# A Mamba block with a routed FFN: the last C product moves to VectorE, the last batch is routed ahead of all FFN tiles, the tiles run in three phases, and each B product stands ahead of the C sum

## The chip, the cores and the metric

The kernel runs on one core of one Trainium2 chip, in fp32. The metric is the device time of one execution in microseconds (us). Before the change the median of 3 runs is 590.0 us (589.59 to 590.13).

## What is computed

x is (8, 512, 128): 8 batches of 512 tokens with 128 channels. A Mamba (selective scan) block works on each batch, and then each token goes to one of 8 experts. Cut to what matters:

```python
xz = x @ W_in.T;  x_in, z = split(xz)                 # 256 inner channels
x_conv = silu(depthwise_conv4(x_in) + conv_b)
ssm_in = x_conv @ W_xproj.T                           # 1 dt, 16 B, 16 C per token
delta = softplus(dt_raw @ W_dt.T + b_dt)
h = exp(delta * A) * h + delta * B_ssm * x_conv       # scan over 512 tokens, 16 states
y = sum over states of h * C  +  x_conv * D
x = layernorm(x + (y * silu(z)) @ W_out.T)
top1 = argmax(x @ Wr);  w_top1 = softmax(top 2 logits)[0]
out = layernorm(x + w_top1 * (gelu(x @ W1[top1]) @ W2[top1]))
```

## The kernel before

It is written engine by engine: each engine has one program in a fixed order, and semaphores tie them together.

**The scan stage** takes the batches one after the other, and a batch in 16 units (a unit is 2 states of one half of the channels). In this text U, scan, C product and Y followed by a number belong to that unit of a batch. For each unit:

- ScalarE makes the decays (L983).
- TensorE makes the B product U, 16 matmuls into one of two PSUM buffers (`make_ub`, L629; rows L646). A buffer is written again once the scan of the unit before has read it: U11 waits for scan 9.
- VectorE runs two scans, one for each state (`scan`, rows L1223). Its output lies in one of 4 buffers `hs`.
- GpSimd multiplies by C (`times_c`, L1532, rows L1538) into one of 4 buffers `hc`. The C product of unit n waits for the C sum Y of unit n-4, which frees its buffer.
- TensorE adds the result up, turned round, in PSUM (`y_sum`, L650; rows L664). It lags 4 units behind (`YLAG`), and for units 0 and 1 it first puts in the skip term (L659), which waits until ScalarE has copied out the sums of the batch before (`copy_y`, L966).

TensorE's order in one unit is set by `slot` (L716): first Y of unit i-4, then U of unit i+1, then a share of the work that prepares the next batches (dt, B and C rows, z, convolution, output projection). In slot 8 (`GATE_AT`) it first turns y of the batch before (`turn_y`, L674), which VectorE then gates (L1230). U10 waits for that gate. Between the scans VectorE also does the four steps of the logarithm after units 4 to 7 (L1206, 128x1024), and after unit 8 `delta` (L1212).

**The end of the scan stage.** The last batch (b = 7) has its own body. Its last C product frees the last hs; then y is turned, gated and projected, normalized (`norm` on GpSimd, L1548, then ScalarE L995), and its tokens are routed. Routing runs in three parts (`PARTS`): batches 0 to 3, 4 to 6, and 7. For each part TensorE turns the tokens and makes logits (L804, L811), VectorE chooses the expert, TensorE ranks (L821), VectorE works out a slot for each token, and GpSimd scatters 128 tokens at a time to DRAM, sorted by expert (`rows_out`, rows L1597). `norm` stands on GpSimd between these scatters.

**The FFN stage** takes 39 tiles of 128 sorted tokens (`NSL`). A table made by VectorE (`first_table`, `second_table`) says which expert and which rows each has. Tiles 0 to 7 are tiles that are full with the first part alone; tiles 8 to 38 need all tokens. For each tile SP loads the rows into one of 8 buffers (`load_tile`, L531), TensorE turns them (L829), ScalarE copies them and the expert's W1 (L1124, L1119), TensorE multiplies (up, L842), ScalarE applies Gelu (L1129), TensorE multiplies by W2 (down, L851), VectorE adds the residual and takes statistics (L1442 to L1454), GpSimd takes the root (L1616) and scatters the result (L1607). SP also writes 8 blocks of zeros behind the experts' tokens (`pad`, L537) before tile 8 is loaded. The routing of the last batch, with its `norm`, is written between tiles 0 to 3 (`chain`, on TensorE L871, ScalarE L1148 and VectorE L1464), and so is the second table.

## Time and profile before

| | us |
|---|---|
| median of 3 runs | 590.0 |
| the profiled execution, its own time | 589.0 |
| its span, first to last instruction | 587.2 |

| engine | busy us | share |
|---|---|---|
| TensorE (PE) | 517.0 | 88% |
| weight loads (PEld) | 416.4 | 71% |
| VectorE (DVE) | 461.4 | 79% |
| ScalarE (ACT) | 392.8 | 67% |
| GpSimd (POOL) | 448.1 | 76% |

Shares are averages over stages with different limits. In the page's 40 slices TensorE shows a 9 from slice 5 to slice 25; slices 30 to 35 show 7, 6, 6, 3, 7, 6, and three nines follow. A busy figure counts an instruction from start to end; the idle time before an instruction stands with what ended it.

### The profile page before, as it was taken

What the parts mean: (1) busy time and instruction counts of PE and PEld (TensorE: products, weight loads), DVE (VectorE), ACT (ScalarE), POOL (GpSimd) and SP (SyncE); (2) the same over time, 40 slices, a digit from 0 to 9 for tenths busy, and PEclk for the clock granted to TensorE, in tenths of its full rate; (3) what the DMA queues carried; (4) which work ended last, traced back from release to release, by engine and by line L of the source; (5) the groups of instructions that cost most, each with busy time, mean ns of one, the idle gap of its engine ahead of it and who ended that gap; (6) DMA issues with size and microseconds to landing.
All of it is one profiled execution on the core that took longest, in us unless ns stands there. A gap on an engine that the chain in (4) does not pass through costs nothing. (4 is left out here: it accounts for less than half of the span.)

```text
span 587.2 us, 12445 instructions
## 1 busy us (share of the span) xinstructions
PE 517.0 (88%) x4513; PEld 416.4 (71%) x4513; DVE 461.4 (79%) x749; ACT 392.8 (67%) x626; POOL 448.1 (76%) x291
## 2 busy tenths in 40 slices
PE   6868999999999999999999999799976637699980
PEld 3446787787778777777867787688865637599980
DVE  4778798988998898899889888998899417456670
ACT  4899598488848967884897588587430336377730
POOL 5266987888887988898898879889857774457773
PEclk9999999999999999999999999999978559699995
DMA  6622433524642623424342434434224121222210
GB/s 219 201 110 76 145 129 141 148 91 158 242 142 93 207 94 136 157 93 133 127 144 78 147 117 150 148 126 147 107 73 153 50 74 55 74 67 65 72 44 5
DMA packets 35261, 69.59 MB, mean 119 GB/s; under 512 B 13550, under 2 KB 21106, under 8 KB 33024
## 3 DMA queue, kind: packets, MB, share of 16 engines
q1 hardware_dynamic: 32928, 64.55, 33.3%
q0 software_dynamic: 2272, 4.24, 2.2%
q8 instruction: 37, 0.61, 0.4%
q14 instruction: 24, 0.20, 0.1%
HBM read 60.85 MB, written 8.37 MB: 118 GB/s over the span
## 5 line engine op out<-in xcount | busy, mean ns | idle before, releaser
L1538 POOL TENSOR_TENSOR hc<-hs,csb 128x1024 f32<-128x1024 f32 x128 | 323.4, 2539 | 72.1 <-DVE hs L1223 51.2
L1223 DVE TENSOR_TENSOR_SCAN hs<-da,UB 128x512 f32<-128x512 f32 x256 | 293.3, 1200 | 42.1 <-PE UB L646 42.1
L983 ACT ACTIVATE da<-delta,A 128x512 f32<-128x512 f32 x256 | 172.1, 717 | 44.9 <-DVE hs L1223 44.8
L646 PE MATMUL UB<-diagb,uT 64*128 64x128 f32 x2048 | 155.9, 291 | 5.7 <-DVE hs L1223 5.7
L646 PEld LDWEIGHTS UB<-diagb,uT 64*128 64x128 f32 x2048 | 130.4, 189 | 28.6 <-issue 18.6
L664 PE MATMUL Y<-ident,hc 128*128 128x128 f32 x1024 | 136.3, 277 | 0.4 <-POOL hc L1538 0.4
L664 PEld LDWEIGHTS Y<-ident,hc 128*128 128x128 f32 x1024 | 116.8, 142 | 25.6 <-issue 17.5
L1607 POOL DMA_INDIRECT out_dram<-hs,num x39 | 39.1, 1002 | 11.0 <-issue 9.0
L851 PE MATMUL Y<-w_sb,da 128*128 x312 | 42.5, 283 | 3.0 <-DVE hs L1442 3.0
L948 ACT ACTIVATE sq<-ex,logp 128x1024 f32<-128x1024 f32 x32 | 36.5, 1148 | 12.5 <-DVE sq L1206 12.3
L842 PE MATMUL UB<-hs,da 128*128 128x128 f32 x312 | 44.0, 287 | 0.0
L1442 DVE SCALAR_TENSOR_TENSOR hs<-Y,hs 128x128 f32<-128x128 f32 x39 | 13.7, 350 | 38.4 <-PE Y L851 37.7
L1597 POOL DMA_INDIRECT sorted_tokens<-x,slot x32 | 31.2, 975 | 15.2 <-issue 15.0
L851 PEld LDWEIGHTS Y<-w_sb,da 128*128 128x128 f32 x312 | 39.3, 199 | 3.3 <-issue 3.2
L842 PEld LDWEIGHTS UB<-hs,da 128*128 128x128 f32 x312 | 40.7, 204 | 0.3 <-ACT da L1119 0.2
L1129 ACT ACTIVATE da<-UB 128x512 f32<-128x512 f32 x39 | 23.3, 597 | 18.3 <-PE UB L842 18.0
L1206 DVE SCALAR_TENSOR_TENSOR sq<-sq 128x1024 f32<-128x1024 f32 x24 | 28.8, 1201 | 0.3
L995 ACT ACTIVATE x<-rs,shifts,rstd 128x128 f32<-128x128 f32 x32 | 13.1, 482 | 21.0 <-POOL shifts L1559 21.0
L1119 ACT COPY da<-diagb 128x512 f32 x39 | 24.1, 619 | 4.4 <-DVE rows L1378 2.5
L1616 POOL TENSOR_TENSOR rs<-ve,half_neg 128x2 f32<-128x2 f32 (+2 forms) x17 | 13.2, 776 | 15.9 <-DVE ve L1454 15.9
L576 PE MATMUL CB<-x,wconv 128*128 128x512 f32 x48 | 23.8, 618 | 0.0
L576 PE MATMUL PJ<-x,wconv 128*128 128x512 f32 x48 | 23.8, 618 | 0.0
(203 smaller groups left out, 579.7 us busy)
## 6 DMA issues: line engine op xcount, KB each, us to landing
csb<-C_rows SPq DMA_DIRECT2D x64, 512.0 KB, 3.7
diagb<-B_diagonals SPq DMA_DIRECT2D x15, 1024.0 KB, 6.6
hs<-sorted_tokens SPq DMA_DIRECT2D x39, 65.0 KB, 1.9
B_diagonals<-sz SPq DMA_DIRECT2D x2, 1024.0 KB, 6.2
xtok<-in_x SPq DMA_DIRECT2D x8, 256.0 KB, 3.0
w_sb<-in_w SPq DMA_DIRECT2D x1, 2048.0 KB, 9.3
diagb<-in_w SPq DMA_DIRECT2D x1, 2048.0 KB, 8.0
x<-in_xT SPq DMA_DIRECT2D x1, 1536.0 KB, 8.6
```

Source lines behind the costliest of these rows:

```text
L576: last = nc.tensor.matmul(bank, wconv[:, h, k, :], xflat[:, bass.ds(b.n * XS + k, L)], start=(k == 0), stop=(k == KC - 1))
L646: last = nc.tensor.matmul(token_rows(b.buffer(i), r, j), uT[rows, b.par, j, h, :], diagb[rows, g, j, :, at:at + 2], start=True, stop=True)
L664: last = nc.tensor.matmul(Y[:, h, j * P:(j + 1) * P], hc[:, i % NB4, a, j * P:(j + 1) * P], ident[:, :], is_transpose=True, start=False, s ...
L842: last = nc.tensor.matmul(hidden(j)[:, c * P:(c + 1) * P], w1_tile[:, j.s, c * P:(c + 1) * P], xsT[:, j.s, :], start=True, stop=True)
L851: last = nc.tensor.matmul(Y[:, j.k % 2, 0:DM], hidT[:, j.s, c * P:(c + 1) * P], w2_sb[:, c * DM:][:, bass.ds(e, DM)], start=(c == 0), stop ...
L948: nc.scalar.activation(sq[:, i % NSQ, :, :], ex[:, :, :], ACT.Square, bias=logp[:, i:i + 1]).then_inc(s_sq, 1)
L983: nc.scalar.activation(da[:, i % NB4, a, :], delta[:, b.par, h, :], ACT.Exp, scale=A[:, h, 2 * p + a:2 * p + a + 1]).then_inc(s_a, 1)
L1206: nc.vector.scalar_tensor_tensor(sq[:, i % NSQ, :, :], sq[:, i % NSQ, :, :], LOG_PQ[i][1], before, ALU.add, ALU.mult).then_inc(s_lg, 1)
L1223: nc.vector.tensor_tensor_scan(hs[:, i % NB4, a, :], da[:, i % NB4, a, :], UB[b.buffer(i)][:, :, :, a].rearrange("p j t -> p (j t)"), 0.0, ...
L1538: nc.gpsimd.tensor_tensor(hc[:, i % NB4, :, :], hs[:, i % NB4, :, :], csb[:, p % NCB, :, :], ALU.mult).then_inc(s_hc, 1)
L1597: nc.gpsimd.indirect_dma_start(xs_d, bass.IndirectOffsetOnAxis(ap=slot[:, t:t + 1], axis=0), x1[:, t, :], None).then_inc(s_sc[part], 16)
L1607: nc.gpsimd.indirect_dma_start(out, bass.IndirectOffsetOnAxis(ap=num[:, n % NRES:n % NRES + 1], axis=0), res[:, n % NRES, :], None, bounds ...
```

## The change

Four things change.

1. `slot` issues U of unit i+1 ahead of Y of unit i-4. Only slot 8 keeps its Y ahead, since it stands beside `turn_y`.
2. The last C product of batch 7 (unit 15) is done by VectorE (`last_times_c`), not by GpSimd; TensorE waits for it on a semaphore of its own. GpSimd's two `norm` of batches 6 and 7 stand ahead of scatters 2 and 13, before ahead of scatters 2 and 14. y of batch 7 is turned before the tokens of batch 6 are, and `first_table` comes after the gate.
3. The routing of batch 7 (turn, logits, ranks; normalize, copy, exp; choose, place, weigh) stands ahead of tile 0 on all engines.
4. The tiles run in phases of 8, 12 and 19. Tiles 8 to 19 are tiles full with the first two parts of the tokens and need only their scatters (28 of 32). SP writes the zeros after the load of tile 15. There are three tables; the third is made in pieces between tiles 0 to 5, before the second stood in one piece after tile 2. TensorE and ScalarE go from tile 8 to tile 38 without a break.

```diff
-CHAIN_TURN = 1
-CHAIN_LOGITS = 2
-CHAIN_RANK = 3
-POOL_LAST_NORM = 14
+POOL_NORM_TILES = (2, 13)
...
-FIRST = 8
+PHASES = (0, 8, 20, NSL)
+FIRST = PHASES[1]
@@ SP
-            sp.wait_ge(s_sc[0], 16 * (PARTS[0][1] - PARTS[0][0]))
-            for j in range(FIRST):
-                load_tile(Tile(j))
-            sp.wait_ge(s_cnt, 1)
-            for e in range(NE):
-                pad(e)
-            sp.wait_ge(s_tab, 2)
+            for part in range(2):
+                sp.wait_ge(s_tab, part + 1)
+                sp.wait_ge(s_sc[part], 16 * (PARTS[part][1] - PARTS[part][0]))
+                for j in range(*PHASES[part:part + 2]):
+                    load_tile(Tile(j))
+                    if j == 2 * RING - 1:
+                        sp.wait_ge(s_cnt, 1)
+                        for e in range(NE):
+                            pad(e)
+            sp.wait_ge(s_tab, 3)
             sp.wait_ge(s_zf, 16)
             sp.wait_ge(s_pad, 16 * NE)
-            for part in range(1, len(PARTS)):
-                sp.wait_ge(s_sc[part], 16 * (PARTS[part][1] - PARTS[part][0]))
-            for j in range(FIRST, NSL):
+            sp.wait_ge(s_sc[2], 16 * (PARTS[2][1] - PARTS[2][0]))
+            for j in range(*PHASES[2:4]):
                 load_tile(Tile(j))
@@ TensorE, slot
                     y_sum(b, i - YLAG)
+                if i + 1 < NU:
+                    make_ub(b, i + 1)
+                elif more:
+                    make_ub(b.step(1), 0)
                 if i >= YLAG:
                     if i != GATE_AT:
                         y_sum(b, i - YLAG)
                 elif not b.first:
                     y_sum(b.step(-1), i - YLAG + NU)
-                if i + 1 < NU:
-                    make_ub(b, i + 1)
-                elif more:
-                    make_ub(b.step(1), 0)
@@ TensorE, end of the last batch
                 for i in range(NU - YLAG, NU):
                     y_sum(b, i)
-                    if i == NU - 2:
-                        pe.wait_ge(s_h, 2 * B * NU - 2)
-                        turn_tokens(EG, ub_bank(0, 0))
+                pe.wait_ge(s_h, 2 * B * NU)
+                turn_y(b, 1)
+                turn_tokens(EG, ub_bank(0, 0))
                 logits(EG)
-                turn_y(b, 1)
                 out_proj(b, PJ)
                 ranks(1, CB)
+                pe.wait_ge(s_oa, B)
+                turn_tokens(NG - 1, PJ)
+                logits(NG - 1, PJ)
+                ranks(2, PJ)
@@ ScalarE, tiles
-            tiles(0, FIRST, chain)
+            for n in range(STAGE):
+                copy_w1(Tile(n))
+            normalize(Batch(0, B - 1))
+            copy_turned(NG - 1, PJ)
+            exp_difference(2)
+            tiles(0, FIRST)
@@ VectorE
+            def last_times_c(b):
+
+                dve.wait_ge(s_h, 2 * B * NU)
+                dve.wait_ge(s_C[(NU // 2 - 1) % NCB], 16 * (NU // 2 // NCB) * B)
+                dve.wait_ge(s_y, B * NU - NB4)
+                nc.vector.tensor_tensor(hc[:, (NU - 1) % NB4, :, :], hs[:, (NU - 1) % NB4, :, :],
+                                        csb[:, (NU // 2 - 1) % NCB, :, :], ALU.mult).then_inc(s_hcl, 1)
...
+                    if i == NU - 1:
+                        last_times_c(b)
                     if i == LAST_STAT:
                         stats(b.step(-1))
                         mean_var(b.step(-1))
+                gate(b, 1)
                 first_table()
-                gate(b, 1)
...
                 weigh(1)
+                second_table()
+                read_logits(2, PJ)
+                choose(2)
+                place(2, PJ)
+                weigh(2)
@@ GpSimd
-                for i in range(NU):
+                for i in range(NU - 1):
                     times_c(b, i)
...
-                    if i == LAST_NORM:
-                        norm(b.step(-1))
                 for t in range(sorted_now, PARTS[0][1]):
-                    if t == POOL_LAST_NORM:
-                        norm(b)
+                    if t in POOL_NORM_TILES:
+                        norm(b.step(POOL_NORM_TILES.index(t) - 1))
                     rows_out(0, t)
```

TensorE's order around slot 8 of a batch in the middle (UB0 and UB1 are the two buffers of U, CB and PJ take the convolution). Before:

```order
L576 MATMUL CB<-x1,wconv 128x512 x2
L674 MATMUL UB1<-ident,yg 128x128 x8
L664 MATMUL Y<-ident,hc 128x128 x8
L646 MATMUL UB0<-diagb,uT 128x128 x8
L664 MATMUL Y<-ident,hc 128x128 x8
L646 MATMUL UB1<-diagb,uT 128x128 x8
L576 MATMUL PJ<-x1,wconv 128x512 x2
L664 MATMUL Y<-ident,hc 128x128 x8
L646 MATMUL UB0<-diagb,uT 128x128 x8
```

After:

```order
L667 MATMUL Y<-ident,hc 128x128 x8
L576 MATMUL CB<-x1,wconv 128x512 x2
L677 MATMUL UB1<-ident,yg 128x128 x8
L667 MATMUL Y<-ident,hc 128x128 x8
L646 MATMUL UB0<-diagb,uT 128x128 x8
L646 MATMUL UB1<-diagb,uT 128x128 x8
L667 MATMUL Y<-ident,hc 128x128 x8
L576 MATMUL PJ<-x1,wconv 128x512 x2
L646 MATMUL UB0<-diagb,uT 128x128 x8
```

One more C sum (Y3) stands between U8 and `turn_y`, and from `turn_y` to U11 (the last row of each) stand one C sum fewer: Y4 and Y5, before Y4, Y5 and Y6.

TensorE's order from the last C sums to the first tile (hotb are the chosen experts of a part, hs in L829 and L835 the loaded rows of a tile). Before:

```order
L664 MATMUL Y<-ident,hc 128x128 x24
L804 MATMUL UB0<-ident,x1 128x128 x4
L664 MATMUL Y<-ident,hc 128x128 x8
L811 MATMUL CB<-wr_sb,cx 128x8 x4
L674 MATMUL UB1<-ident,yg 128x128 x8
L624 MATMUL PJ<-wout,yg 128x128 x8
L821 MATMUL CB<-hotb1,tri 128x96
L822 MATMUL CB<-hotb1,ones 128x96
L829 MATMUL UB1<-ident,hs 128x128 x2
```

After:

```order
L667 MATMUL Y<-ident,hc 128x128 x32
L677 MATMUL UB1<-ident,yg 128x128 x8
L810 MATMUL UB0<-ident,x1 128x128 x4
L817 MATMUL CB<-wr_sb,cx 128x8 x4
L624 MATMUL PJ<-wout,yg 128x128 x8
L827 MATMUL CB<-hotb1,tri 128x96
L828 MATMUL CB<-hotb1,ones 128x96
L810 MATMUL PJ<-ident,x1 128x128 x4
L817 MATMUL PJ<-wr_sb,cx 128x8 x4
L827 MATMUL PJ<-hotb2,tri 128x32
L828 MATMUL PJ<-hotb2,ones 128x32
L835 MATMUL UB1<-ident,hs 128x128 x2
```

The turn, the logits and the ranks of batch 7 now stand ahead of the first tile, and the last C sum no longer waits behind the tokens of batch 6.

VectorE's order after the first tile's statistics; before, the third tile's are followed by place, weigh and all of this table:

```order
L1472 CAST pads<-start_rows3 1x8
L1361 TENSOR_TENSOR counts<-start_rows3,start_rows0 1x8
L1362 TENSOR_SCALAR counts<-counts 1x8
L1363 TENSOR_TENSOR u<-counts,thr 1x256
L1402 TENSOR_REDUCE counts<-u 1x8
L1403 TENSOR_TENSOR counts<-counts,done 1x8
L1404 SCALAR_TENSOR_TENSOR ends<-ones_f,counts 1x8
L1405 SCALAR_TENSOR_TENSOR step<-counts,step 1x8
L1370 TENSOR_TENSOR u<-tno,ends 1x248
```

After, the rows from the first tile on:

```order
L1483 CAST pads<-start_rows3 1x8
L1491 SCALAR_TENSOR_TENSOR hs<-Y,hs 128x128
L1496 BN_STATS st2<-hs 128x6
L1498 CAST num<-hs 128x1
L1499 BN_AGGR mv2<-st2 128x2
L1503 TENSOR_SCALAR ve2<-mv2 128x1
L1406 TENSOR_TENSOR counts<-full,ends 1x8
L1407 TENSOR_SCALAR counts<-counts 1x8
L1408 TENSOR_TENSOR counts<-counts,full 1x8
L1409 TENSOR_TENSOR done<-done,counts 1x8
L1491 SCALAR_TENSOR_TENSOR hs<-Y,hs 128x128
```

The cast of the padding rows now stands ahead of tile 0, and behind each of the first tiles stand a few operations of the third table.

## Rows read from the trace of the kernel before

**Rows 1.** Busy time by stretch; columns as the first row names them.

```profile
core 0: us, PE busy (x) PEld busy (x) DVE busy (x) ACT busy (x) POOL busy (x), PEclk, DMA share, GB/s
250.60:303.40 52.80, 52.19 (x469) 39.87 (x470) 47.13 (x49) 40.80 (x62) 44.91 (x23) 1.00 0.38 126
451.00:476.00 25.00, 10.05 (x46) 9.40 (x46) 12.10 (x47) 5.97 (x12) 19.68 (x25) 0.51 0.13 41
515.00:570.00 55.00, 55.00 (x495) 55.00 (x495) 36.10 (x173) 37.07 (x81) 39.00 (x43) 1.00 0.24 63
```

**Rows 2.** Timeline of TensorE, batch 4: start, us, instruction, idle before.

```profile
254.15 0.66 PE L659 MATMUL Y<-ident,cx 128*128 128x128 f32 x4 [0.35 <-ACT yg L966]
...
265.74 1.20 PE L646 MATMUL UB<-diagb,uT 64*128 64x128 f32 x16
...
268.69 1.03 PE L674 MATMUL UB<-ident,yg 128*128 128x128 f32 x8
...
270.53 1.19 PE L646 MATMUL UB<-diagb,uT 64*128 64x128 f32 x16
...
272.68 1.19 PE L646 MATMUL UB<-diagb,uT 64*128 64x128 f32 x16
...
275.62 1.03 PE L664 MATMUL Y<-ident,hc 128*128 128x128 f32 x8
276.59 1.20 PE L646 MATMUL UB<-diagb,uT 64*128 64x128 f32 x16
```

**Rows 3.** Timeline of VectorE over the same stretch.

```profile
269.83 1.23 DVE L1230 TENSOR_TENSOR yg<-UB,sz 128x1024 f32<-128x1024 f32 x1 [0.52 <-PE UB L674]
270.98 3.23 DVE L1212 SCALAR_TENSOR_TENSOR delta<-sq,relu 128x1024 f32<-128x1024 f32 x1
274.13 6.76 DVE L1223 TENSOR_TENSOR_SCAN hs<-da,UB 128x512 f32<-128x512 f32 x6
```

**Rows 4.** Timeline of GpSimd over the same stretch.

```profile
259.27 9.97 POOL L1538 TENSOR_TENSOR hc<-hs,csb 128x1024 f32<-128x1024 f32 x3 [0.53 <-DVE hs L1223]
...
270.77 2.35 POOL L1538 TENSOR_TENSOR hc<-hs,csb 128x1024 f32<-128x1024 f32 x1 [1.54 <-PE Y L664]
```

**Rows 5.** All instructions of the delta line: min, median, max in ns.

```profile
L1212 DVE SCALAR_TENSOR_TENSOR delta<-sq,relu x7: 1194/3229/3230, 61.6 to 375.8; 128x1024 f32<-128x1024 f32 x7
```

**Rows 6.** Timeline of GpSimd, then SP, at the scatters.

```profile
446.35 2.36 POOL L1538 TENSOR_TENSOR hc<-hs,csb 128x1024 f32<-128x1024 f32 x1
...
449.92 2.35 POOL L1538 TENSOR_TENSOR hc<-hs,csb 128x1024 f32<-128x1024 f32 x1
...
472.86 0.96 POOL L1597 DMA_INDIRECT sorted_tokens<-x,slot  x1 [0.30 <-issue]
...
495.24 0.96 POOL L1597 DMA_INDIRECT sorted_tokens<-x,slot  x1 [6.26 <-issue]
...
476.21 8.49 SPq L535 DMA_DIRECT2D hs<-sorted_tokens  x8
495.26 8.03 SPq L539 DMA_DIRECT2D sorted_tokens<-zero  x8
```

**Rows 7.** Timeline of TensorE in the FFN stage.

```profile
478.27 0.45 PE L829 MATMUL UB<-ident,hs 128*128 128x128 f32 x1 [10.91 <-DMA hs<-sorted_tokens]
...
484.00 1.15 PE L851 MATMUL Y<-w_sb,da 128*128 x8
...
499.08 4.57 PE L851 MATMUL Y<-w_sb,da 128*128 x24 [3.00 <-DVE hs L1442]
508.60 0.45 PE L829 MATMUL CB<-ident,hs 128*128 128x128 f32 x1 [4.95 <-DMA hs<-sorted_tokens]
...
514.38 1.15 PE L851 MATMUL Y<-w_sb,da 128*128 x8
...
567.45 2.84 PE L851 MATMUL Y<-w_sb,da 128*128 x24
```

**Rows 8.** The page's group of the W1 copies: busy us, mean ns | idle before.

```profile
L1119 ACT COPY da<-diagb 128x512 f32 x39 | 24.1, 619 | 4.4 <-DVE rows L1378 2.5
```

More of the change, by code:

```diff
@@ L260, in build @@
         done = sb("done", [1, NE + 1])
-        step = sb("step", [1, 2, NE])
-        ends = sb("ends", [1, 2, NE])
+        step = sb("step", [1, 3, NE])
+        ends = sb("ends", [1, 3, NE])
         pads = sb("pads", [1, NE], mybir.dt.int32)
@@ L528, in _ @@
             sp.dma_start(w1_sb.rearrange("p (e h) -> p e h", e=NE), w1).then_inc(s_w1, 16)
-            sp.wait_ge(s_hc, B * NU)
+            sp.wait_ge(s_hc, B * NU - 1)
+            sp.wait_ge(s_hcl, 1)
             def load_tile(j):
@@ L660, in y_sum @@
                                          ident[:, :], is_transpose=True, start=(j == 0), stop=False)
-                pe.wait_ge(s_hc, b.unit(i) + 1)
+                if b.last and i == NU - 1:
+                    pe.wait_ge(s_hcl, 1)
+                else:
+                    pe.wait_ge(s_hc, b.unit(i) + 1)
                 for a in range(2):
@@ L854, in down, with tiles @@
                 last.then_inc(s_m2, 1)
-            def tiles(start, end, between):
+            def tiles(start, end):
                 tile_in(Tile(start))
@@ L1129, in gelu, with tiles @@
                 nc.scalar.activation(hidT[:, j.s, :], hidden(j), ACT.Gelu).then_inc(s_ge, 1)
-            def tiles(start, end, between):
-                for n in range(start, start + STAGE):
-                    copy_w1(Tile(n))
+            def tiles(start, end):
+                if start:
+                    for n in range(start, start + STAGE):
+                        copy_w1(Tile(n))
                 copy_tile(Tile(start))
@@ L1374, in table, with first_rows @@
                                              ALU.mult))
-                link(nc.vector.tensor_tensor(moved, seen, step[:, phase, :].unsqueeze(1).to_broadcast([1, n, NE]),
-                                             ALU.mult))
+            def first_rows(phase):
+                first, end = PHASES[phase:phase + 2]
+                seen, moved = past[:, 0, 0:end - first, :], past[:, 1, 0:end - first, :]
+                link(nc.vector.tensor_tensor(moved, seen, step[:, phase, :].unsqueeze(1)
+                                             .to_broadcast([1, end - first, NE]), ALU.mult))
                 link(nc.vector.tensor_reduce(expf[:, first:end], moved, axis=AX, op=ALU.add))
@@ L1394, in first_table @@
[L1394 to L1407 removed]
+                experts(0)
@@ new lines, in first_table, with third_table @@
+                first_rows(0)
+            def second_table():
+                take(0)
+                tiles_of(1, 0)
+                without_done(1)
+                experts(1)
+                first_rows(1)
+            def third_table(n):
+                if n == 0:
+                    take(1)
+                if n == 1:
+                    tiles_of(2, P - 1)
+                if n == 3:
+                    without_done(2)
+                if n == 4:
+                    experts(2)
+                if n == 5:
+                    first_rows(2)
@@ L1462, in final_norm @@
                                         ALU.subtract, ALU.mult).then_inc(s_fin, 1)
-            def chain(n):
-                if n == CHAIN_LOGITS:
-                    read_logits(2, PJ)
-                    choose(2)
-                if n == CHAIN_RANK:
-                    place(2, PJ)
-                    weigh(2)
-                    nc.vector.tensor_copy(pads[:, :], start_rows[3][0:1, :]).then_inc(s_cnt, 1)
-                    second_table()
             for n in range(FIRST):
                 j = Tile(n)
-                chain(n)
                 add_expert(j)
```

85 lines of the change are left out of this document (40 added, 45 removed).

## Prediction

> **What bounds the kernel now.** I read busy time by stretch first, since a mean over the span mixes three stages. In the scan stage one middle batch takes 52.80 us and TensorE is busy for 52.19 of them; VectorE is for 47.13, GpSimd for 44.91 [rows 1]. So TensorE sets the pace, with 0.6 us idle a batch. In the middle (451 to 476 us) all are mostly idle: a chain runs from the last scan over norm, scatter and load. In the last stretch TensorE is at 55.00 of 55.00 [rows 1]. The FFN timeline shows what lies between [rows 7]: tiles 0 to 7 take from 478.27 to 499.08 + 4.57 = 503.65, then TensorE idles 4.95 for a load, then 31 tiles go without a break.
>
> **Terms of the FFN stage.** The second run is the price list [rows 7]: first tile in at 508.60, first down 514.38 (5.78 later); from there to 567.45 are 28 steps, 53.07 / 28 = 1.895 a tile; the last three downs take 2.84. Eight tiles at that rate take 5.78 + 5 x 1.895 + 2.84 = 18.1 us. They took 25.4, since the last batch's routing and the second table stand between them (the three downs at 499.08 waited 3.00 for VectorE). The third table's pieces stay on VectorE. In the second run it is busy for 36.10 of 55.00 us over 29 tiles [rows 1], which leaves 0.65 us free in each 1.9. The second table in one piece, with place and weigh, cost three downs a wait of 3.00 [rows 7]; cut in five, it runs over the free time by little: between 0 and 3.0 I take 0.5. Gain 25.4 - 18.6 = **6.8**.
>
> The gap: from 503.65 to the first down of the second run (514.38) are 10.7 us. Now tile 8 needs only the second part's scatters. They are the next 12 after the one at 472.86, at 1.26 each (0.96 + 0.30 of issue, [rows 6]), so the last is issued near 489, lands near 491.4 (the first part's took 476.21 - 473.82 = 2.4), and tile 8 is on chip near 493.4, before phase 0 ends (496.9). Left are four W1 copies that ScalarE does ahead of the tile's copy (4 x 0.62 [rows 8], of which the last two downs, 1.9, cover most: 0.7 of idle PE) and three ups ahead of a down (2.9): 3.8 in place of 10.7. Gain **6.9**. Tiles 16 to 19 wait on SP: 8 loads from 491.4 at 1.06 (8.49 / 8), 8 pads (8.03), the next load and 2 us to land give 511; TensorE wants it near 512. The cover is 1 us only. Scatters of the third part were held back 6.26 by their slots [rows 6]; now they follow at once, and end near 494.
>
> **The chain that starts phase 0** gains and loses. The last C product leaves GpSimd (2.35, [rows 6]). VectorE pays about 1.2 (the shortest delta, 128x1024 with two SBUF inputs, is 1.194 [rows 5]), but product 14 is then running on GpSimd, and the two exclude one another: rows 5 has 3.229 as its median, and in batch 4 delta (270.98, 3.23 long) ends 1.1 us after the C product of 270.77 (2.35 long) does [rows 3, 4]. Contained in this: slot 8 makes batch 7 one us later (below), so product 14 ends at 446.35 + 2.36 + 1.0 = 449.7 [rows 6] and VectorE's at 450.9; stats and mean, some 1.3, follow to 452.2, which is when norm began before (449.92 + 2.35). The second norm moves ahead of one scatter more; it waited for nothing much. Scatters 2 to 15 and both norms are the same number of operations. **0**, between -1.3 (stats in time) and +3. The routing of batch 7 now has to end before tile 0: its norm ends near 470.2 (452.2, two norms of 2.0 and 11 scatters at 1.26), and normalize, turn, copy, logits and choose take some 7.3 more at the low clock of this stretch (0.51 granted, [rows 1]): ranks at 477.5, against the first tile in at 478.27 [rows 7]. Hidden by 0.8 us; each microsecond above goes into the end.
>
> **The Trainium skill** (SBUF — State Buffer, section Who interferes with whom) says that a VectorE instruction with two SBUF inputs and a GpSimd one that reads SBUF lock each other out for a whole instruction, in order of issue. By that rule the trace agrees, and the moved product costs 1.2 plus what is left of product 14. Without it the chain would be 1.2 us shorter.
>
> **The order of U and Y.** TensorE is the bound and the work is the same; what counts is idle time. In a slot the cyclic order U, share, Y becomes U, Y, share: nothing between two U changes, and the sums lag one unit more. Two places differ.
>
> Slot 8: from `turn_y` (268.69) to U11 (276.59) TensorE had 7.90 us of work: turn and Y4 1.84, U9 with Y5 2.15, U10 with the convolution 2.94, Y6 0.97 [rows 2]. VectorE's chain beside it is as long: gate 269.83, delta to 274.13, scan 9 to 276.46, which is 274.13 + 2 x 1.127 and the last bit of pipeline [rows 3]; U11 may start about 0.12 later. Now Y6 comes behind U11, and only 6.9 us of work lie beside a chain of 7.9: TensorE **idles 1.0** in each such batch, because Y3 has moved ahead of `turn_y` and pushes gate and delta back. In batch 1 this only uses up the unit by which U ran ahead in batch 0; batches 2 to 5 pay 0.96 each. Batch 6 has no convolution and VectorE bounds it there; batch 7's is in the chain above.
>
> Slot 4: the skip term waited 0.35 for ScalarE's copy of y [rows 2]. U5 now stands ahead of it and covers it: -0.35 in batches 1 to 6.
>
> Ports: a C product waits for Y of 4 units before, and that Y now ends later by one U or more, so GpSimd's products move against VectorE's logarithm steps. Three of them took 9.97 in place of 3 x 2.35, since each waited out a step [rows 4]. Now some steps wait for products: by my schedule +1.1 at the first step and +0.2 at the others, 1.7 in all. In batches 2 to 5 VectorE had 0.52 idle ahead of the gate [rows 3] and gains 1.0 there by the later `turn_y`, just enough. In batch 6, bound by VectorE, it counts: +1.7, and its 0.35 is in it.
>
> Sum: -0.35 (batch 1) + 4 x 0.6 + 1.7 = **+3.7**. From below it can be -3.7 (all 0.6 of idle PE in six batches goes), from above +8 (four more batches pay the 1.1 of the first step).
>
> **The sum.** Against the profiled execution (span 587.2, own time 589.0, 1.0 under the median): -6.8 - 6.9 + 0 + 3.7 = -10.0. The span becomes 577.2, the execution 579.0, the median 590.0 - 10.0 = **580.0**. What follows the last down (GpSimd's scatters) is the same: GpSimd's lag behind tile 9 grows by about 2 us and is made up at 0.3 a pair.
>
> **Rivals.**
>
> (a) *The scan stage costs nothing or gains*: the C product after unit 8 starts 0.2 us before delta does (270.77 against 270.98, [rows 3, 4]). If the new order lets delta be first, it takes 1.2 in place of 3.2, scan 9 is 2 us earlier and the idle of slot 8 is gone. Then the scan stage is -2 to +0.5 and the time 574.5 to 577. For: the margin is small. Against: Y4 and the gate both hang on `turn_y`, so the 0.2 is kept.
>
> (b) *Phase 0 or 1 waits again*: the routing of batch 7 ends after the load (0.8 us of cover), or tile 16 waits behind the pads (1 us). Half of the 13.7 lost would need 7 us of it; 3 to 5 is what two such waits can give: 583 to 585. For: both covers are thin. Against: SP and GpSimd start earlier than they are needed elsewhere.
>
> (c) *Slower than before*: one mechanism, the port lock in the scan stage. Each of four logarithm steps waits out a whole C product (2.35), 9.4 us a batch, less 1.5 of idle ahead of the gate: 8 x 6 = 47 us, 624. It decides from (13.7 / 6 =) 2.3 us a batch. For: delta does pay 2.0 in six batches [rows 5]. Against: a product that starts after a step has waited for it, and so most steps come first. The lock is the one of the page named above.
>
> (d) *The change does nothing for the FFN*, because something else holds tile 8 until all is scattered: 590 + 3.7 - 6.8 = 587. Against: no wait for the third part stands ahead of the load of tile 20 on SP; TensorE waits for the third part's slots, which are there at 480.
>
> **Numbers.** Forecast 0.55 (own range 577.5 to 582.5: the bounds of the scan term nearer than its ends, and 0 to 3 of the tables), (a) 0.22, (b) 0.15, (c) 0.05, (d) 0.03. The range 574.5 to 585.5 takes in (a) and (b) and leaves out (c), (d) and the ends of the scan term's bounds. A measurement of this kernel can tell 0.2% (1.2 us) from no change. Faster by more: 0.94, all but (c) and a hundredth of (b) and (c) together that ends within 0.2%; slower: 0.05.
>
> **What would show it.** Right: downs of tiles 0 to 19 at 1.9 us steps with a hole of about 3 us at tile 8, and no idle of 4.95; SP's pads among the loads with tile 16 in time; in slot 8 an idle of about 1 us before U11 that VectorE's scan ends, in batches 1 to 5; a period of 53.4 in place of 52.8; the skip term without its 0.35; the first load near 476 plus the delay of the scan stage. Wrong: a period of 52.5 or less (a), holes ahead of tile 0 or 16 (b), logarithm steps of over 2 us in every unit (c), or GpSimd's norm waiting for VectorE's last product by more than 2 us.

## The result, and the profile after

The changed kernel takes **580.64 us** (median of 4, 580.07 to 581.72) against 589.8 for the kernel before (median of 4, 588.62 to 590.13): a ratio of 0.984, 95% interval 0.982 to 0.986. The forecast was 580.0. The profiled execution of the changed kernel was the longest of its four (span 579.9, own time 581.72), that of the kernel before took 589.0. So the traces, compared term by term below, differ by 7.3 us where the medians differ by 9.2; the executions of one kernel lie 0.5 to 5 us apart.

TensorE in the FFN stage, timeline of the changed kernel (start, us, instruction, idle before), the rows that answer to [rows 7]:

```profile
481.39 0.45 PE L835 MATMUL UB<-ident,hs 128*128 128x128 f32 x1 [1.48 <-DMA hs<-sorted_tokens]
...
487.63 1.06 PE L857 MATMUL Y<-w_sb,da 128*128 x8
...
499.82 0.61 PE L857 MATMUL Y<-w_sb,da 128*128 x4
...
500.94 1.13 PE L848 MATMUL UB<-hs,da 128*128 128x128 f32 x8 [0.29 <-issue]
...
503.62 1.13 PE L848 MATMUL UB<-hs,da 128*128 128x128 f32 x8 [0.43 <-ACT da L1121]
504.63 1.15 PE L857 MATMUL Y<-w_sb,da 128*128 x8
...
515.61 0.33 PE L835 MATMUL CB<-ident,hs 128*128 128x128 f32 x1 [2.24 <-DMA hs<-sorted_tokens]
...
560.17 2.89 PE L857 MATMUL Y<-w_sb,da 128*128 x24
```

The reader is to see five stretches. The first tile goes in at 481.39, not 478.27: **+3.1**. Phase 0 lasts to 499.82 + 0.61 = 500.43, 19.0 us in place of 25.4: **-6.3**. From there to the next phase's first down (504.63) are 4.2 us in place of 10.7: **-6.5**. From that down to the last three (560.17) are 55.5 us in place of 53.1, because of a new idle of 2.24 that a load ends: **+2.5**. What follows is 19.7 us in both. Sum: -7.3, which is 579.9 - 587.2.

Where the +3.1 comes from is read off one instruction that stands once in each batch, GpSimd's first step of the norm. In the kernel before:

```profile
138.39 0.21 POOL L1553 TENSOR_TENSOR rstd<-mv,vare 128x4 f32<-128x4 f32 x1
...
349.32 0.20 POOL L1553 TENSOR_TENSOR rstd<-mv,vare 128x4 f32<-128x4 f32 x1
398.87 0.20 POOL L1553 TENSOR_TENSOR rstd<-mv,vare 128x4 f32<-128x4 f32 x1
452.22 0.21 POOL L1553 TENSOR_TENSOR rstd<-mv,vare 128x4 f32<-128x4 f32 x1
```

and in the changed one:

```profile
138.20 0.20 POOL L1591 TENSOR_TENSOR rstd<-mv,vare 128x4 f32<-128x4 f32 x1
...
348.39 0.20 POOL L1591 TENSOR_TENSOR rstd<-mv,vare 128x4 f32<-128x4 f32 x1
399.83 0.21 POOL L1591 TENSOR_TENSOR rstd<-mv,vare 128x4 f32<-128x4 f32 x1
454.35 0.19 POOL L1591 TENSOR_TENSOR rstd<-mv,vare 128x4 f32<-128x4 f32 x1 [0.56 <-DVE mv L1254]
```

These rows close batches 1, 5, 6 and 7. Batches 2 to 5 take 210.19 in place of 210.93: **-0.7**, that is 52.55 each and not 52.73. Batch 6 takes 51.44 in place of 49.55: **+1.9**. Batch 7 takes 54.52 in place of 53.35: **+1.2**. From the last row to the first tile load (478.79) are 24.44 in place of 23.99: **+0.4**. With -0.2 before the first row that is +2.6 at the load; tile 0 then goes in 2.6 after it and not 2.1.

The slot of the gate in batch 4 of the changed kernel, TensorE, VectorE and GpSimd, to be laid beside [rows 2 to 4]:

```profile
268.14 1.04 PE L677 MATMUL UB<-ident,yg 128*128 128x128 f32 x8
...
269.98 2.12 PE L646 MATMUL UB<-diagb,uT 64*128 64x128 f32 x32
...
275.95 1.19 PE L646 MATMUL UB<-diagb,uT 64*128 64x128 f32 x16 [1.11 <-DVE hs L1227]
...
266.88 2.32 DVE L1227 TENSOR_TENSOR_SCAN hs<-da,UB 128x512 f32<-128x512 f32 x2
269.28 1.22 DVE L1234 TENSOR_TENSOR yg<-UB,sz 128x1024 f32<-128x1024 f32 x1
270.43 3.23 DVE L1216 SCALAR_TENSOR_TENSOR delta<-sq,relu 128x1024 f32<-128x1024 f32 x1
...
270.22 2.35 POOL L1576 TENSOR_TENSOR hc<-hs,csb 128x1024 f32<-128x1024 f32 x1 [1.05 <-PE Y L667]
```

The idle of 1.0 before U11 that was forecast is there (1.11), and the product still starts 0.2 us ahead of delta, which takes 3.23. Yet the batch is shorter. TensorE is busy for less, by stretch (columns as in [rows 1], one batch of the changed kernel):

```profile
249.96:302.53 52.57, 51.19 (x469) 39.04 (x470) 48.00 (x48) 40.52 (x62) 42.49 (x22) 1.00 0.36 127
```

51.19 us of busy time; one batch of the kernel before (52.73 us from 250.60) has 52.12, with the same 469 matmuls. So 0.9 us less work of the same kind and 0.77 more idle: that is a batch of 0.16 less.

Batch 6 has a second cause in it. TensorE of the changed kernel, one stretch of it (columns as in [rows 1]; the clock is the third number from the end), and then TensorE of a kernel that has the same code but for SyncE's order (below, the pads between loads 7 and 8):

```profile
380.16 1.19 PE L646 MATMUL UB<-diagb,uT 64*128 64x128 f32 x16 [2.43 <-DVE hs L1227]
381.29 1.97 PE L667 MATMUL Y<-ident,hc 128*128 128x128 f32 x8
382.00:384.00 2.00, 2.00 (x13) 1.67 (x13) 2.00 (x3) 1.62 (x2) 1.32 (x2) 0.50 0.09 25
...
379.37 1.19 PE L646 MATMUL UB<-diagb,uT 64*128 64x128 f32 x16 [2.43 <-DVE hs L1227]
380.49 1.09 PE L667 MATMUL Y<-ident,hc 128*128 128x128 f32 x8
```

Both idle 2.43 ahead of U11, where the kernel before idles 1.40. Behind it the granted clock of the changed kernel is 0.50 (its lower level, 1.2 GHz) from 382 to 384 us, a sum takes 1.97 us and not 1.09, and VectorE waits 0.55 and 0.71 for the next B products. In the other kernel the clock stays at 1.00, and batch 6 takes 49.99 us and not 51.44. Of the six kernels here with this scan code up to batch 6, four take 51.44 to 51.48, this one 49.99, and one, with the clock low for longer, 52.70. So some 1.5 of the +1.9 are a fall of the clock that not every execution has, and 0.4 are left for the order (49.99 against 49.55).

### The profile page after: what moved, and what is told of

It reads as the page before. It is cut to its first block and busy times, and to the rows that moved or that the text cites. A ratio compares the mean times of both kernels' runs of the same rounds, so it can differ in the third digit from the quotient of the medians.

```text
span 579.9 us, 12472 instructions
## 1 busy us (share of the span) xinstructions
PE 513.0 (88%) x4513; PEld 412.4 (71%) x4513; DVE 472.4 (81%) x771; ACT 390.4 (67%) x624; POOL 433.0 (75%) x290
## 5 line engine op out<-in xcount | busy, mean ns | idle before, releaser
L1576 POOL TENSOR_TENSOR hc<-hs,csb 128x1024 f32<-128x1024 f32 x127 | 307.1, 2430 | 89.0 <-PE Y L667 58.2
L667 PE MATMUL Y<-ident,hc 128*128 128x128 f32 x1024 | 140.4, 282 | 0.0
L667 PEld LDWEIGHTS Y<-ident,hc 128*128 128x128 f32 x1024 | 113.4, 143 | 13.7 <-issue 1.0
L950 ACT ACTIVATE sq<-ex,logp 128x1024 f32<-128x1024 f32 x32 | 36.5, 1147 | 10.9 <-DVE sq L1210 10.6
L857 PE MATMUL Y<-w_sb,da 128*128 x312 | 41.0, 276 | 0.3 <-DVE hs L1491 0.3
L857 PEld LDWEIGHTS Y<-w_sb,da 128*128 128x128 f32 x312 | 37.8, 192 | 0.6 <-issue 0.5
L1210 DVE SCALAR_TENSOR_TENSOR sq<-sq 128x1024 f32<-128x1024 f32 x24 | 30.5, 1271 | 0.3
L1583 POOL TENSOR_TENSOR u<-delta,xc 128x512 f32<-128x512 f32 x14 | 17.4, 1267 | 7.0 <-DVE delta L1216 7.0
L576 PE MATMUL CB<-x,wconv 128*128 128x512 f32 x48 | 22.6, 593 | 0.0
L576 PE MATMUL PJ<-x,wconv 128*128 128x512 f32 x48 | 22.6, 593 | 0.0
```

Source lines behind the costliest of these rows:

```text
L576: last = nc.tensor.matmul(bank, wconv[:, h, k, :], xflat[:, bass.ds(b.n * XS + k, L)], start=(k == 0), stop=(k == KC - 1))
L667: last = nc.tensor.matmul(Y[:, h, j * P:(j + 1) * P], hc[:, i % NB4, a, j * P:(j + 1) * P], ident[:, :], is_transpose=True, start=False, s ...
L857: last = nc.tensor.matmul(Y[:, j.k % 2, 0:DM], hidT[:, j.s, c * P:(c + 1) * P], w2_sb[:, c * DM:][:, bass.ds(e, DM)], start=(c == 0), stop ...
L950: nc.scalar.activation(sq[:, i % NSQ, :, :], ex[:, :, :], ACT.Square, bias=logp[:, i:i + 1]).then_inc(s_sq, 1)
L1210: nc.vector.scalar_tensor_tensor(sq[:, i % NSQ, :, :], sq[:, i % NSQ, :, :], LOG_PQ[i][1], before, ALU.add, ALU.mult).then_inc(s_lg, 1)
L1576: nc.gpsimd.tensor_tensor(hc[:, i % NB4, :, :], hs[:, i % NB4, :, :], csb[:, p % NCB, :, :], ALU.mult).then_inc(s_hc, 1)
```

## Experiments

Times are medians; each kernel ran beside the kernel before (589.7 to 590.3). Intervals are of the ratio to it.

### The order of U and Y, undone and alone

```diff
-                if i + 1 < NU:
-                    make_ub(b, i + 1)
-                elif more:
-                    make_ub(b.step(1), 0)
                 if i >= YLAG:
                     ...
+                if i + 1 < NU:
+                    make_ub(b, i + 1)
+                elif more:
+                    make_ub(b.step(1), 0)
```

> The changed kernel with the sums of a slot put back ahead of the B products, all else as changed. Theory A (what its trace seems to say): the new order makes a middle batch 0.16 us shorter (52.57 against 52.73) in batches 1 to 5, but costs 2.5 in batch 6 and, by a VectorE cast of 0.17 that lasts 2.10 beside a product of GpSimd, 1.4 in batch 7. So with the old order U12 of batch 7 stands near 431.5 and not 433.20, the product of unit 13 near 442.6 and not 445.66, the first tile load near 475.7 and not 478.79, and the time is 580.6 - 3.1 = 577.5. Theory B (the term of the prediction): the order costs 3.7, nearly all in batches 2 to 5 at 0.6 each, so their period falls by 0.6 to 52.0 when it is undone, time 577. Theory C: the order is worth nothing or gains; time 580.6 to 583.

Measured: 578.13 (577.75 to 578.94), ratio 0.980 (0.979 to 0.982): 2.5 us **faster** than the changed kernel. By the rows of the norm: batches 2 to 5 take 210.94 (138.56 to 349.50), batch 6 49.55, batch 7 52.38. The first load goes out at 475.74. Theory A holds in sum and in the direction of each part (batch 6 gives back 1.9 where it said 2.5, batch 7 2.1 where it said 1.4; in batch 6 the granted clock stays at 1.00 here, and TensorE idles 1.40 ahead of U11); B falls, since the period goes up to 52.73 and not down to 52.0, though the sum comes out alike; C falls.

What made the matmuls shorter shows in the groups of TensorE over one batch (244 to 296; busy us, mean ns), of the changed kernel and then of the one with the old order:

```profile
L576 PE MATMUL CB<-x,wconv 128*128 128x512 f32 x8 | 3.8, 593 | 0.0
```

```profile
L576 PE MATMUL CB<-x,wconv 128*128 128x512 f32 x8 | 4.0, 618 | 0.0
```

A share costs less right behind a sum Y (128 rows of weights, as its own) than right behind a B product U (64 rows): 593 against 618 ns for a convolution's matmul, and 275 against 288 for one of the output projection (L624). The sums pay a little of it back (278 against 274 ns). Between them the slots save some 0.9 us a batch. The Trainium skill (TensorEngine Tiling (Array Packing), section Key Properties) says that a change of tiling mode drains TensorE. The number of such changes in a slot is the same in both orders, and the trace adds that it is not the same which matmul comes first behind one; that this is the cause was not tried apart.

> The kernel before with only this: in a slot the B product of the next unit stands ahead of the sum of C products. Theory A: the period falls from 52.73 to 52.57, with an idle of about 1.1 us before U11 of each batch; the first tile load comes 3.1 us later than 476.21; time 589.8 + 3.1 = 592.9. Theory B (the prediction's term): period 53.4, time 593.5. Theory C (the order gains): under 589.8.

Measured: 590.57 (10 executions, 588.87 to 592.34), ratio 1.001 (0.999 to 1.0025). The trace follows A in the scan stage: batches 2 to 5 take 210.21 (136.94 to 347.15), batch 6 51.46, batch 7 55.57, and from the first of these rows to the first load it is 3.5 us longer than in the kernel before. The medians show 0.6 of it, give or take 1.0, and a gain is not excluded by them. What the order costs is thus -2.5 in the changed kernel when taken out, and 3 by the trace but only about 0.6 by the medians when put in alone. Part of the gap is which execution the trace shows: five of the ten took 588.87 to 589.94 and five 591.20 to 592.34, and the trace is of one of the latter (591.67), in which the granted clock fell in batch 6 as above (0.56 from 380 to 382 us). The rest stays open. That the order is a gain is not shown.

### The last batch

> The changed kernel with the last C product computed by GpSimd again, behind the scatter of tile 1 and ahead of the first norm. Theory A: GpSimd's queue is the chain that starts phase 0. The product of unit 14 ends at 451.81, a scatter takes it to 453.0, the product to 455.5, and norm starts there and not at 454.35: first load and time 1.1 us later, 581.7. Rival: the 0.56 us that norm waited for VectorE and the 0.8 us by which the scatter beside VectorE's product was longer outweigh the 2.35 us of the product; no difference or faster, 580 to 580.6. Second rival: batch 7's second half, whose product is 2.6 us later, becomes the chain: 583.

The edit takes `last_times_c` from VectorE's list into GpSimd's, at unit 15. Measured: 580.53 (578.24 to 582.39), ratio 0.983 (0.980 to 0.986): the medians do not tell it from the changed kernel. In the trace norm starts 55.28 after that of batch 5 and not 54.52, so the product on VectorE is worth 0.8 us there, not the 2.35 it takes off GpSimd; up to the first load 0.45 of it are left (79.41 against 78.96 us from the row that closes batch 6).

This run and the changed kernel together show the stall that makes batch 7 late. In the changed kernel, VectorE and GpSimd:

```profile
440.72 2.10 DVE L1359 CAST slot<-slotf 128x16 uint32<-128x16 f32 x1
...
440.43 2.36 POOL L1576 TENSOR_TENSOR hc<-hs,csb 128x1024 f32<-128x1024 f32 x1 [0.73 <-PE Y L667]
```

With the product back:

```profile
440.09 2.43 DVE L1355 TENSOR_TENSOR pos<-pos,hot 128x128 f32<-128x128 f32 x1
...
442.97 0.17 DVE L1359 CAST slot<-slotf 128x16 uint32<-128x16 f32 x1
...
437.55 4.72 POOL L1566 TENSOR_TENSOR hc<-hs,csb 128x1024 f32<-128x1024 f32 x2 [1.43 <-PE Y L667]
```

The cast takes 0.17 when nothing stands in its way and 2.10 when it starts 0.3 us behind a product. Where the times fall otherwise, another small step pays instead (2.43, and not 0.40), and the cast is at 0.17. In the old order three products run on end in 7.0 us and hit only one such step, of 1.72. The Trainium skill (SBUF — State Buffer, section Who interferes with whom) counts casts and copies among what can lock against GpSimd; the trace agrees for this cast of 16 elements a partition.

> The changed kernel; in the last batch, from unit 9 on, the sum of a slot stands ahead of the B product again. Theory A: the step of VectorE that was blocked for 2 us (the cast of the slots) met a GpSimd product that the new order had moved against it; with the old order it takes 0.17 again, and the time from the norm of batch 5 to that of batch 6 falls from 54.5 to 52.4, as in the kernel with the old order all through. Time 580.6 - 2.1 = 578.5. Theory B: the block moves to another VectorE step of that stretch, or the lateness comes from the slots up to 8, which keep the new order: 580.6, between 580 and 581.

The edit: in the last batch, past the gate, `y_sum` stands ahead of `make_ub`. Measured: 578.76 (577.42 to 579.51), ratio 0.980 (0.976 to 0.983). The cast is at 0.17 again. Batch 7 takes 53.09, where the old order all through has 52.38: two thirds of the expected 2.1 in the trace, and 1.9 by the medians. A holds, with 0.7 that units 0 to 8 keep.

> The changed kernel; VectorE's last C product now comes behind the statistics of batch 6 and not ahead of them. Theory A: the statistics (1.4 us) need nothing of the product, and norm (at 454.35, with 0.56 of waiting for them) starts as soon as GpSimd has issued the scatter behind its own product of unit 14, at 453.0 to 453.8; the product then runs from about 452.0, when that of unit 14 is over, and takes 1.2 and not 2.25, so batch 7's last sum is not later. First tile load 0.6 to 1.3 us earlier, time 579.7, between 579.3 and 580. Rival: the scatter that was 0.8 us longer beside VectorE's product is now longer still, and nothing is gained: 580.6.

Measured: 580.62 (579.55 to 582.51), ratio 0.985 (0.983 to 0.988): no difference by the medians. By the trace batch 7 takes 53.80 and not 54.52, 0.7 less, of which 0.3 are the cast, which took 1.82 here and not 2.10. VectorE and GpSimd of this kernel:

```profile
450.58 1.19 DVE L1447 TENSOR_TENSOR hc<-hs,csb 128x1024 f32<-128x1024 f32 x1
...
450.77 1.90 POOL L1633 DMA_INDIRECT sorted_tokens<-x,slot  x1 [0.17 <-DVE mv L1254]
452.69 0.21 POOL L1591 TENSOR_TENSOR rstd<-mv,vare 128x4 f32<-128x4 f32 x1
```

VectorE's product is now 1.19, not 2.25, as expected. But a scatter issued 0.2 us behind its start takes 1.90, and in the changed kernel one beside the same product takes 1.81; with no such product beside it (the kernel with the product back) it is 1.01. So most of what the product gave goes there. By the medians the rival holds (580.6); the trace has some of both.

### The FFN stage

```diff
                 sp.wait_ge(s_sc[part], ...)
+                if part:
+                    sp.wait_ge(s_sc[2], ...)
                 for j in range(*PHASES[part:part + 2]):
```

> The changed kernel, where the load of tile 8 also waits until all 32 scatters have landed (so the second phase loses its early start; tables and routing stay ahead of tile 0). Theory A: the scatters end at 496.5 anyway, since the routing of the last batch no longer stands between tiles. Load 8 goes out near 499.3 and lands near 501.4, 1.1 us after tile 8 is wanted; loads 8 to 15 end near 507.8 and the load of tile 16, behind eight pads, goes out 3.3 us later than now (513.34). Time 580.6 + 3.3 = 584. Rival B: the early start of tile 8 is what closed the gap of 10.7 us; without it the 6.5 us come back, 587. Rival C: no difference, 580.6, if tile 16 is late for another reason than the loads ahead of it.

Measured: 586.97 (584.51 to 588.4), ratio 0.995 (0.992 to 0.997). SyncE and TensorE of this kernel:

```profile
499.13 8.49 SPq L534 DMA_DIRECT2D hs<-sorted_tokens  x8
...
517.32 11.98 SPq L534 DMA_DIRECT2D hs<-sorted_tokens  x9
...
519.29 0.33 PE L837 MATMUL CB<-ident,hs 128*128 128x128 f32 x1 [2.73 <-DMA hs<-sorted_tokens]
```

The load of tile 8 (499.13) stands where A put it, that of tile 16 (517.32) 0.7 later. TensorE waits 0.41, 0.76 and 0.88 for tiles 8 to 10 and 2.73 for tile 16: 4.8 in place of 2.24. Its profiled execution took 585.62, 3.9 above that of the changed kernel, which is A (3.3); 3.7 of it lie between tile 0 and the last three downs (481.49 to 564.00). The medians differ by 6.3, more than A can explain and as much as B says. The trace shows no gap of 10 us, so B's mechanism is not there; why the medians stand further apart than the traces is open. What follows either way: holding tile 8 does not bring 10.7 us back. Two other things closed most of the gap. The scatters no longer wait 6.26 for their slots [rows 6]: the last is issued at 495.5 and not at 499.1, and phase 0 ends 3 us sooner. And in the kernel before, what SyncE waited for last ahead of tile 8 was not a scatter but the zeros (line, what, us, times, longest):

```profile
SPq L154 <- DMA sorted_tokens<-zero: 2.4, 1, 2.4
```

They went out from 495.26 to 503.29 [rows 6], and the load of tile 8 at 506.59; in the changed kernel and in this one they stand behind tile 15. How the gap divides between the two was not tried apart.

> The changed kernel with SyncE's eight pads put between the loads of tile 7 and tile 8, not between 15 and 16. Theory A: tile 16 was 2.24 us late because the loads of tiles 8 to 15 each wait for the slot of the ring of eight that tiles 0 to 7 free one by one (the last goes out at 503.65), and the pads (8.09) came behind these. The pads now run from about 488.4 to 496.5; load 8 lands near 499.4 where tile 8 goes in at 500.26, tile 9 near 500.5 where it goes in at 500.37. The hole at tile 16 goes: 580.6 - 2.2 = 578.4, up to 579 if tiles 8 and 9 come late. Theory B: tile 16 waited for the ring itself, not for the pads: no difference, 580.6. Theory C: the pads hold tile 8 by more than they gave: 581 to 583.

In the changed kernel SyncE's queue reads:

```profile
478.79 24.86 SPq L534 DMA_DIRECT2D hs<-sorted_tokens  x16
504.43 8.09 SPq L538 DMA_DIRECT2D sorted_tokens<-zero  x8
513.34 15.98 SPq L534 DMA_DIRECT2D hs<-sorted_tokens  x11
```

With the pads between loads 7 and 8 (one number in the condition, `RING - 1` for `2 * RING - 1`), SyncE and then TensorE:

```profile
485.48 8.73 SPq L538 DMA_DIRECT2D sorted_tokens<-zero  x8
495.19 35.02 SPq L534 DMA_DIRECT2D hs<-sorted_tokens  x22
...
498.20 0.33 PE L835 MATMUL PJ<-ident,hs 128*128 128x128 f32 x1 [0.46 <-DMA hs<-sorted_tokens]
```

Measured: 578.05 (576.63 to 579.43), ratio 0.979 (0.976 to 0.983): 2.6 us faster than the changed kernel, expected 1.6 to 2.2. The hole of 2.24 is gone, 0.46 and 0.15 stay at tiles 9 and 11. From tile 0 in to the last three downs (478.25 to 555.06) are 76.8 us, in the changed kernel 78.8. A holds in that the pads no longer stand ahead of tile 16; what part of its lateness is the ring's was not tried apart.

### The gate's slot

```diff
                         turn_y(b.step(-1), 1 - b.buffer(GATE_AT))
+                    y_sum(b, i - YLAG - 1)
                     y_sum(b, i - YLAG)
                 ...
-                    if i != GATE_AT:
+                    if i not in (GATE_AT - 1, GATE_AT):
```

> The changed kernel with the sum of unit 3 moved behind turn_y, so that slot 8 is turn_y, Y3, Y4, U9. Theory P (the step of the prediction): turn_y stood one sum (0.97) later than before and pushed gate and delta back; now they come 1 us earlier, the idle of 1.11 before U11 goes, and a middle batch takes 51.5 instead of 52.57; time 580.6 - 5.5 = 575. Theory V: in the changed kernel VectorE is busy without a break from 254 to 281, so the gate waits for scan 8 and not for turn_y, Y4 ends where it did, the product of unit 8 still starts ahead of delta, and nothing changes: idle 1.1, 52.6 a batch, 580.6.

Measured: 574.15 (574.03 to 574.51), ratio 0.972 (0.969 to 0.975): 6.5 us faster than the changed kernel. VectorE, GpSimd and TensorE in batch 4:

```profile
263.23 2.32 DVE L1228 TENSOR_TENSOR_SCAN hs<-da,UB 128x512 f32<-128x512 f32 x2
265.48 1.19 DVE L1235 TENSOR_TENSOR yg<-UB,sz 128x1024 f32<-128x1024 f32 x1
266.59 2.60 DVE L1217 SCALAR_TENSOR_TENSOR delta<-sq,relu 128x1024 f32<-128x1024 f32 x1
269.12 6.76 DVE L1228 TENSOR_TENSOR_SCAN hs<-da,UB 128x512 f32<-128x512 f32 x6
...
265.75 5.67 POOL L1577 TENSOR_TENSOR hc<-hs,csb 128x1024 f32<-128x1024 f32 x2 [3.57 <-PE Y L667]
...
271.49 1.20 PE L646 MATMUL UB<-diagb,uT 64*128 64x128 f32 x16 [0.26 <-DVE hs L1228]
```

The time says theory P, the rows say a third thing. Counted from scan 8, the gate starts at 2.25 and not 2.40: `turn_y` had held it by 0.15 only, since scan 8 ends there. But the product of unit 7, which waits for Y3, has moved too and now starts 2.52 behind scan 8, where the product of unit 8 started at 3.34. It is over sooner, delta takes 2.60 and not 3.23, and scan 9 starts at 5.89 and not 6.70. Of the idle of 1.11 before U11, 0.26 is left, and batches 2 to 5 take 51.73 each (136.19 to 343.12), batch 6 49.89, batch 7 54.23. So 0.15 of the 0.8 is P's and the rest is a shorter lock. Of the 6.5 us, batches 2 to 5 give 3.3 (206.93 against 210.19).

> The changed kernel with the sum of unit 4 behind U9 as in every other slot, so that slot 8 is turn_y, U9, Y4. The product of unit 8 waits for that sum and starts 1.1 us later, behind delta. Theory V (VectorE's chain with the 2.03 us that delta is blocked makes the idle): delta takes 1.2 in place of 3.23, scan 9 starts 2 us earlier, TensorE's idle of 1.11 before U11 goes, and a middle batch takes 51.4 to 51.6 in place of 52.57: 6 batches by 1.0, less what batches 6 and 7 give back; 575. Rival: GpSimd's product, now held until delta ends, comes 1.4 us later and delays the sums and the scans that wait for it, so that the idle turns up in another slot: 580 to 582.

The edit takes the special case out, so that slot 8 is `turn_y`, U9, Y4. Measured: 576.27 (574.89 to 578.79), ratio 0.977 (0.972 to 0.981). VectorE and GpSimd:

```profile
268.41 1.22 DVE L1214 SCALAR_TENSOR_TENSOR delta<-sq,relu 128x1024 f32<-128x1024 f32 x1
...
269.62 2.35 POOL L1574 TENSOR_TENSOR hc<-hs,csb 128x1024 f32<-128x1024 f32 x1 [2.46 <-PE Y L667]
```

Theory V holds as to delta: it is first now, takes 1.22, and the product waits for it. No idle is left before U11, and batches 2 to 5 take 51.86 each (137.55 to 345.00), 0.7 less than in the changed kernel; expected were 1.0 to 1.2. TensorE is then busy for 51.57 of 51.90 us, so it bounds the batch, and the rest of the 2 us that delta got back does nothing.

### Together

> The changed kernel with four edits at once: Y3 behind turn_y, the old order from unit 9 of the last batch, the statistics ahead of VectorE's last product, and five of the eight pads between loads 7 and 8, one each behind loads 12, 13 and 14. If the terms add: 574.15 (measured for the first alone) - 1.9 (the old order in the last batch) - 0.9 (statistics) - 2.4 (no hole at tile 16, and none at tile 8, since SyncE idles there for 3 to 5 us) = 569.0. If the stall of VectorE turns up in another step once the order is changed in two places, 571.

Measured: **569.76** (568.9 to 569.9), ratio 0.966 (0.964 to 0.967): 10.9 us under the changed kernel, 20 under the kernel before, 0.8 over the sum of the terms. TensorE has no idle for a load past tile 1.

> The four edits, and besides phases 0 and 1 of the FFN joined to one run of 39 tiles without an end at tile 8: TensorE and ScalarE wait for the second table ahead of tile 0 (it is there 4 us before), the final norms of tiles 0 to 7 follow two at a time behind the additions of tiles 8 to 13. From the end of phase 0 to the first down of phase 1 are 4.2 us in the changed kernel, of which 1.0 is work that a joined run has too: 3.2 to gain. Theory A: tile 8 then goes in 6 us earlier than now, while its load lands about 1.1 us later than that, as the scatters of part 1 end when they end: 2.1 gained, 567. Rival: VectorE waits for GpSimd's root for tiles 0 to 7 (1.7 us, behind the last scatter) between two additions and holds TensorE by 1 to 3 us: 567 to 569.

Measured: 570.42 (569.84 to 574.79), ratio 0.967 (0.965 to 0.968): 0.7 above the four edits and above what both theories gave. Joining the phases gains nothing.

> The kernel with the joined phases, and TensorE's wait for the last part's slots moved from ahead of tile 0 to ahead of tile 8 (it guards a PSUM bank that tile 9 is the first to need). In its trace tile 0 went in at 477.01 behind 1.95 of waiting for these slots, 3.05 after the first load went out; in the kernel with the four edits it was 2.0 to 2.6 after. From there to the last three downs are 76.28 against 76.73 with the phases apart. Theory A: the wait gives 0.5 to 1.1, the joining 0.5, so the time is 1.0 to 1.6 under the 569.8 of the four edits: 568.5. Rival: VectorE and GpSimd, whose final norms and roots are what delays the joined run (a hole of 0.93 at a down of the second part), take it all back: 569.5 to 570.5.

Measured: 570.81 (569.78 to 574.62), ratio 0.969 (0.966 to 0.972). From the first tile in (472.00) to the last three downs (548.49) are 76.5 us against 76.7 with the phases apart. The rival holds: what was to be gained is taken back, and the median lies 0.3 above its range. Two of the holes that took the place of the phase's end, TensorE:

```profile
487.23 0.30 PE L842 MATMUL CB<-ident,hs 128*128 128x128 f32 x1 [0.85 <-DMA hs<-sorted_tokens]
...
514.38 1.15 PE L864 MATMUL Y<-w_sb,da 128*128 x8 [0.92 <-DVE hs L1497]
```

Tile 8 comes as late as the scatters allow, and VectorE, which waits up to 2.71 us for GpSimd's root of two tiles, holds a down later. The end of the phase had hidden both.

## Why the prediction held, point by point

The sum was right to 0.6 us of the median. By the traces it was not so near, -10.0 against -7.3, and three of its terms were off by 2 to 3 us each: the scan stage up to batch 6 cost 1.0 and not 3.7, the chain up to tile 0 cost 2.1 and tile 16 2.5, and not 0. That they cancelled as far as they did is luck.

- **Phase 0, -6.8 forecast, -6.3 measured.** Downs stand 1.89 apart from 487.63 on. The wait for the table's pieces is 0.33, within the 0.5 taken; the first down came 6.2 us behind the first tile, not 5.8, at a granted clock of 0.54 against 0.63 in the run that the price was read from.
- **The gap, -6.9 forecast, -6.5 measured.** 4.2 us instead of 3.8. The forecast's own parts, 0.7 and 2.9, add up to 3.6. Measured are waits of 0.7, three ups of 2.9 in all, and 0.6 in which the rows of four tiles are turned, which the forecast left out. The waits have the forecast size by luck. ScalarE's four W1 copies were over at 500.32, within the last downs, and the wait of 0.29 is for its copy of the rows of tile 8:

```profile
500.57 0.27 ACT L1126 COPY hs<-CB 128x128 f32<-128x128 f32 x1 [0.25 <-PE CB L835]
```

  The wait of 0.43, for tile 10, stands behind a Gelu, one W1 copy and the copy of the rows.
- **Tile 16 in time: the step that failed.** The prediction let loads 8 to 15 go out at 1.06 each from 491.4, and the load of tile 16 near 508. Load 8 went out at 493.75, since the scatters were as late as the chain ahead of them; TensorE wanted tile 16 1.4 later too (513.4), so 1 us of this counts, which is the whole cover. The other 2 us were left out or too small: each load waits for one of eight slots of the ring, which tile 7 frees last, near 502, and the step was 1.16. At that step alone load 15 goes out at 501.9; it went out at 503.3. So the pads began at 504.43 and not at 500, and tile 16 was 2.24 late. This is half of rival (b), at the place that it named and in the main for another reason. The routing's cover of 0.8 held: ranks at 479.72, tile 0 in at 481.39.
- **Slot 8, +0.96 forecast, idle of 1.11 measured.** The rows are as forecast, down to the 0.2 us by which the product precedes delta. The reason given, that `turn_y` pushes the gate back, is right for 0.15 us only; in the new order scan 8 ends just there, since the first logarithm step takes 2.45.
- **The period, 53.4 forecast, 52.55 measured: the term of the scan stage was mis-sized.** The prediction took the work as equal in both orders and counted idle time alone. It is 0.9 us a batch less (593 against 618 ns for a convolution's matmul). The idle time was near the forecast, 0.77 more where it said 0.6. So batches 2 to 5 gave -0.7 and not +2.4. The 0.35 of the skip term went, as forecast.
- **Batch 6, +1.7 forecast, +1.9 measured: near in size, wrong in cause.** VectorE's logarithm steps were to wait for products by 1.7. Only the first does: it takes 2.45, where in the old order it takes 1.39 and a wait of 0.36 follows. In the kernel whose clock did not fall the batch is 0.4 longer and not 1.9; the other 1.5 is TensorE at a granted clock of 0.50, which the prediction did not have.
- **The chain that starts phase 0, 0 forecast, +2.1 measured** (+1.2 to the norm, +0.4 from there to the load, +0.5 from the load to tile 0), inside the bounds of -1.3 and +3. The product on VectorE took 2.25, as worked out, and is worth 0.8 to 1.0 at the norm. What was missing is the cast: the prediction moved the one us of slot 8 through batch 7 and did not look at which of VectorE's small steps the products of units 10 to 12 would meet.
- **Rivals.** (a) fell as to its reason: delta was not first; its period of 52.5 came true in part, from cheaper shares. (c) fell (its 8 x 6 is 48, not 47): the logarithm steps are 2.2 us in the mean for the first of a batch and 1.27 for the others. (d) fell: tile 8 went in before the third part had landed.

## What to carry to other kernels

When a step is moved to another place in an order written by hand, list what waits for it on other engines: the gain and the loss here came less from TensorE's own queue than from which VectorE step a GpSimd product then met, and moving one sum by one place was worth 6.5 us. In a queue with a ring, write down for each entry what frees its slot before you place anything behind it. And a sum that comes out right is no proof of its terms: a run with one part undone and the time between two fixed instructions of each batch showed errors that cancelled. Look also at the granted clock of a stretch in both traces before you give its difference to the new order: in batch 6 that difference was mostly clock.

## What the runs showed that was not expected

- A matmul of 512 columns costs 593 ns on average behind sums and 618 behind B products of 64 rows, at the full granted clock; the same work in another order was 0.9 us a batch cheaper.
- Behind the same idle of 2.43 us the granted clock of TensorE fell to 0.50 in one execution and stayed at 1.00 in another; the batch took 51.44 or 49.99 us.
- A cast of 128x16 took 2.10 in place of 0.17 beside a GpSimd product, a product of 128x128 elements 2.43 in place of 0.40. A small instruction pays the whole rest of the large one.
- GpSimd's scatter is longer beside a VectorE product with two SBUF inputs: 1.81 and 1.90 us against 1.01.
- The best kernel run takes 569.8 us: the change, without its order in the second half of the last batch, with one sum behind `turn_y`, the statistics ahead of the last product, and the pads where SyncE idles.
